# Gated cross-attention with a one-of-eight expert layer: x is loaded a second time already turned, and the row buffers are regrouped

## The edit

The host lays out a second copy of x with the features on partitions, and the kernel loads 112 columns of each of its four feature quarters for each batch, beside the rows (224 KB and 229 KB). VectorE subtracts the tokens' means from that copy for all four quarters; TensorE spreads the means over the partitions with one transpose of a broadcast column into PSUM. The four transposes of normalized x and the ScalarE pass that normalized the rows are gone. The factor 1/std moves into the scale and the bias of the softmax's exponential, with the 1/sqrt(512) folded in. The rows of x have eight slots instead of four, and the new rows are written in place instead of into two slots of their own; the store of a batch no longer holds back the residual add two batches later, but the load of x into its slot. The context of batch i+4 is asked for once batch i has been read out, not behind the store of its new rows. The loops are unrolled by eight instead of four, and the rows of expert tiles are gathered five tiles ahead instead of four. The rank product moves behind the first third of the readout.

```diff
-        x_sb = sb("x_sb", [P, 4, D])
+        x_sb = sb("x_sb", [P, 8, D])
-        xn = sb("xn", [S, D])
-        xnT_full = sb("xnT_full", [P, SE])
+        xc = sb("xc", [P, KC, SE])
+        xnT_full = xc[:, KS, :]
-        x2 = sb("x2", [S, 2, D])
+        x2 = x_sb[0:S, :, :]
...
+        xT_sb = rn[:, :, 0:KC * S]
...
+        mean_ps = small_ps[:, 0:S]
...
-            def load(j):
-                sp.dma_start(x_sb[0:S, j.slot(4), :], x_rows[bass.ds(j.times(S), S), :]).then_inc(x_ld[j.slot(4)], 16)
+            def load_x(j):
+                sp.dma_start(x_sb[0:S, j.slot(8), :], x_rows[bass.ds(j.times(S), S), :]).then_inc(x_ld[j.slot(8)], 16)
+
+            def load_turned(j):
+                sp.dma_start(xT_sb[:, j.slot(2), :], x_turned[bass.ds(j.times(P), P), :]).then_inc(xT_ld[j.slot(2)], 16)
...
+            def next_turned(n):
+                sp.wait_ge(xc_ok, n.times(1, 2))
+                load_turned(n.plus(3))
...
             def keep(i):
                 sp.wait_ge(x2_ok, i.times(1, 1))
-                sp.dma_start(mid[bass.ds(i.times(S), S), :], x2[:, i.slot(2), :]).then_inc(mid_st[i.slot(2)], 16)
-
-            def batch(i):
-                next_w(i)
-                keep(i)
-                load(i.plus(4))
+                sp.dma_start(mid[bass.ds(i.times(S), S), :], x2[:, i.slot(8), :]).then_inc(mid_st[i.slot(8)], 16)
+
+            def next_x(n):
+                if n.at_least(3):
+                    sp.wait_ge(mid_st[n.plus(-3).slot(8)], n.plus(-3).rounds(8) * 16 + 16)
+                load_x(n.plus(5))
+
+            def next_w(n):
+                sp.wait_ge(w_lo_ok, n.times(1, 1))
+                load_w(n.plus(2))
+
+            def next_ctx(n):
+                sp.wait_ge(read_mm, n.times(1, 1))
+                load_ctx(n.plus(4))
+
+            def batch(n):
+                next_turned(n)
+                if n.plus(5).within(B):
+                    next_x(n)
+                if n.at_least(1):
+                    keep(n.plus(-1))
+                next_w(n)
+                next_ctx(n)
...
             def stats1(j):
 
                 a = j.slot(2)
-                if j.at_least(2):
-                    pool.wait_ge(xn_ok, j.times(1, -1))
+                if j.at_least(4):
+                    pool.wait_ge(pr_ok, j.times(1, -3))
                 pool.wait_ge(mv1_ok, j.times(1, 1))
                 pool.tensor_tensor(ve1[:, a, 0:1], mv1[:, a, 1:2], eps[0:S, :], ALU.add).then_inc(ve1_ok, 1)
-                pool.tensor_tensor(ve1[:, a, 1:2], mv1[:, a, 0:1], minus[0:S, :], ALU.mult).then_inc(ve1_ok, 1)
                 pool.wait_ge(ve1_ok, j.times(2, 1))
-                pool.tensor_tensor(ln1[:, a, 0:1], ve1[:, a, 0:1], half[0:S, :], ALU.pow).then_inc(rs1_ok, 1)
+                pool.tensor_tensor(ve1[:, a, 1:2], ve1[:, a, 0:1], dim[0:S, :], ALU.mult).then_inc(ve1_ok, 1)
                 pool.wait_ge(ve1_ok, j.times(2, 2))
-                pool.wait_ge(rs1_ok, j.times(1, 1))
-                pool.tensor_tensor(ln1[:, a, 1:2], ve1[:, a, 1:2], ln1[:, a, 0:1], ALU.mult).then_inc(nm1_ok, 1)
-
-                if j.at_least(4):
-                    pool.wait_ge(lgx_ok, j.times(1, -3))
-                pool.tensor_tensor(std1[:, j.slot(4), :], ve1[:, a, 0:1], ln1[:, a, 0:1], ALU.mult).then_inc(std_ok, 1)
+                pool.tensor_tensor(rs1[:, j.slot(4):j.slot(4) + 1], ve1[:, a, 1:2], half[0:S, :], ALU.pow).then_inc(rs1_ok, 1)
...
             def gather(t):
-                b = t.slot(4)
+                b = t.slot(8)
                 now = gathering.number(t)
-                if t.at_least(4):
-                    pool.wait_ge(y_ok, now - 4)
-                elif t.at == 0:
-                    for s in range(2):
-                        pool.wait_ge(mid_st[s], 16 * (SNAP // 2))
-                if not t.at_least(4):
-                    pool.wait_ge(x2_ok, B - 3 + t.at)
+                if t.at_least(8):
+                    pool.wait_ge(y_ok, now - 8)
+                else:
+                    pool.wait_ge(mid_st[b], 16 * (B // 8))
                 pool.wait_ge(take_ok, now)
                 gathering.begin(t)
...
-                if i.plus(4).within(TILES):
-                    gather(i.plus(4))
+                if i.plus(5).within(TILES):
+                    gather(i.plus(5))
...
-                act.activation(pr[0:S, :], score_ps[a][0:S, 0:M], ACT.Exp, bias=nbias[:, a:a + 1], scale=SCALE,
+                act.activation(pr[0:S, :], score_ps[a][0:S, 0:M], ACT.Exp, bias=nbias[:, a:a + 1], scale=rs1[:, j.slot(4):j.slot(4) + 1],
...
-            def turned_x(j):
-                act.wait_ge(xnT_mm, j.times(1, 1))
+            def high_x(j):
+                act.wait_ge(xc_ok, j.times(1, 1))
                 if j.at_least(1):
                     act.wait_ge(score_mm, j.times(1))
-                act.activation(xnT_hi[:, :, 0:S], xT_ps[:, 0:KS * S].rearrange("p (k s) -> p k s", k=KS),
-                               ACT.Copy).then_inc(xnT_hi_ok, 1)
-
-            def apply1(j):
-                a = j.slot(2)
-                act.wait_ge(nm1_ok, j.times(1, 1))
-                if j.at_least(1):
-                    act.wait_ge(xnT_mm, j.times(1))
-                act.activation(xn[:, :], x_sb[0:S, j.slot(4), :], ACT.Identity, bias=ln1[:, a, 1:2],
-                               scale=ln1[:, a, 0:1]).then_inc(xn_ok, 1)
+                act.activation(xnT_hi[:, :, 0:S], xc[:, 0:KS, 0:S], ACT.Copy).then_inc(xnT_hi_ok, 1)
...
             def residual(j):
 
                 a = j.slot(2)
-                if j.at_least(2):
-                    dve.wait_ge(mid_st[a], j.rounds(2) * 16)
                 dve.wait_ge(rscale_ok, j.times(1, 1))
                 dve.wait_ge(read_mm, j.times(1, 1))
-                dve.scalar_tensor_tensor(x2[:, a, :], read_ps, rscale[:, a:a + 1], x_sb[0:S, j.slot(4), :],
+                dve.scalar_tensor_tensor(x2[:, j.slot(8), :], read_ps, rscale[:, a:a + 1], x_sb[0:S, j.slot(8), :],
                                          ALU.mult, ALU.add).then_inc(x2_ok, 1)
...
             def x_logits(j):
 
-                dve.wait_ge(std_ok, j.times(1, 1))
-                dve.tensor_scalar(lgx[:, j.slot(2), :], score_ps[j.slot(2)][0:S, ME:MG], std1[:, j.slot(4), :], None, ALU.mult
-                                  ).then_inc(lgx_ok, 1)
+                dve.tensor_copy(lgx[:, j.slot(2), :], score_ps[j.slot(2)][0:S, ME:MG]).then_inc(lgx_ok, 1)
...
                 dve.wait_ge(max_ok, j.times(1, 1))
                 if j.at_least(2):
                     dve.wait_ge(pr_ok, j.times(1, -1))
-                dve.tensor_scalar(nbias[:, a:a + 1], nmax[:, a:a + 1], SCALE, None, ALU.mult).then_inc(nbias_ok, 1)
+                dve.wait_ge(rs1_ok, j.times(1, 1))
+                dve.tensor_scalar(nbias[:, a:a + 1], nmax[:, a:a + 1], rs1[:, j.slot(4):j.slot(4) + 1], None, ALU.mult
+                                  ).then_inc(nbias_ok, 1)
...
             def aggregate1(j):
                 a = j.slot(2)
                 now = aggregating1.number(j)
                 if j.at_least(2):
-                    dve.wait_ge(nm1_ok, j.times(1, -1))
+                    dve.wait_ge(ve1_ok, j.times(2, -2))
+                    dve.wait_ge(mean_mm, j.times(1, -1))
                 dve.wait_ge(st1_ok, now)
                 aggregating1.begin(j)
                 dve.bn_aggr(mv1[:, a, :], st1[:, a, :]).then_inc(mv1_ok, 1)
...
                 if soon.within(B):
+                    centre(soon)
                     low_part(soon, 0)
                     low_part(soon, 1)
                 if gated.within(B):
                     place(gated)
                 if soon.within(B):
-                    turned_x(soon)
+                    low_x(soon)
                     low_part(soon, 2)
...
+            def centre(j):
+
+                dve.wait_ge(mean_mm, j.times(1, 1))
+                if j.at_least(1):
+                    dve.wait_ge(xnT_ok, j.times(1))
+                    dve.wait_ge(score_mm, j.times(1))
+                dve.wait_ge(xT_ld[j.slot(2)], j.rounds(2) * 16 + 16)
+                dve.tensor_tensor(xc[:, :, 0:S], xT_sb[:, j.slot(2), :].rearrange("p (k s) -> p k s", k=KC),
+                                  mean_ps.rearrange("p (k s) -> p k s", k=1).to_broadcast([P, KC, S]), ALU.subtract
+                                  ).then_inc(xc_ok, 1)
+
+            def low_x(j):
 
                 dve.wait_ge(xnT_hi_ok, j.times(1, 1))
-                dve.tensor_tensor(xnT_lo[:, :, 0:S], xT_ps[:, 0:KS * S].rearrange("p (k s) -> p k s", k=KS),
-                                  xnT_hi[:, :, 0:S].bitcast(F32), ALU.subtract).then_inc(xnT_ok, 1)
+                dve.tensor_tensor(xnT_lo[:, :, 0:S], xc[:, 0:KS, 0:S], xnT_hi[:, :, 0:S].bitcast(F32), ALU.subtract
+                                  ).then_inc(xnT_ok, 1)
...
-            def x_turn(j):
-                pe.wait_ge(xn_ok, j.times(1, 1))
-
-                for k in range(KC):
```

(126 more changed lines are left out.)

65 lines of the change are left out of this document (28 added, 37 removed).

## The computation

```python
def _layernorm(x, axis=-1, eps=1e-05):
    m = jnp.mean(x, axis=axis, keepdims=True)
    v = jnp.var(x, axis=axis, keepdims=True)
    return (x - m) / jnp.sqrt(v + eps)
...
        scores = jnp.einsum('bsd,bmd->bsm', hidden_states, memory_tokens) * scale
...
        attn = jax.nn.softmax(scores, axis=-1)
        readout = jnp.einsum('bsm,bmd->bsd', attn, memory_tokens)
...
        logits = jnp.einsum('bsh,he->bse', x, Wg)
        probs = jax.nn.softmax(logits, axis=-1)
        idx = jnp.argmax(probs, axis=-1)
...
    x = x + jnp.tanh(g_xattn[0]) * _L0_xattn_ref(_layernorm(x, axis=-1), ctx_2048, mask_BxS2_bk0)
    x = x + jnp.tanh(g_ffn[0]) * _L0_ffn_ref(_layernorm(x, axis=-1), L0_ffn_Wg, L0_ffn_W, L0_ffn_b)
```

## Baseline

| | before |
|---|---|
| time, median of 3 | 383.19 us (382.82 to 386.82) |
| span of the profiled execution (its own time isn't recorded apart from this) | 381.2 us |
| TensorE (PE) busy | 355.9 us, 93% |
| VectorE (DVE) busy | 301.6 us, 79% |
| ScalarE (ACT) busy | 222.1 us, 58% |
| GpSimd (POOL) busy | 226.7 us, 59% |
| mean granted TensorE clock | 0.988 |
| moved by DMA | 67.65 MB, mean 177 GB/s |
| chain that ended last | PE 73%, DVE 11%, DMA 5%, issue 4% |

### Profiler output for the unedited kernel

How to read it: one execution, slowest core, us unless ns; L and a number is a source line. 1 busy time by engine, 2 the same in 40 slices (tenths; PEclk the granted TensorE clock), 3 DMA queues, 4 the chain that set the end, 5 groups by cost and what they waited for, 6 DMA issues and landing times.

```text
span 381.2 us, 9645 instructions
## 1 busy us (share of the span) xinstructions
PE 355.9 (93%) x2052; PEld 300.4 (79%) x2053; DVE 301.6 (79%) x1087; ACT 222.1 (58%) x520; POOL 226.7 (59%) x482
## 2 busy tenths in 40 slices
PE   7799999999999999999999899887899999999980
PEld 7688888888888888888878788665677888878860
DVE  3668889898898898988989999868677677777750
ACT  3577777777767767767766667532433444444410
POOL 5254765666666667566556567747566566667630
PEclk9999999999999999999999999999999999999995
DMA  7958788877989988978876776954645444444400
GB/s 215 269 135 239 183 194 233 205 195 211 219 196 181 239 195 191 253 178 205 235 190 159 193 211 155 252 126 112 166 139 155 150 149 147 133 148 149 161 29 0
DMA packets 31442, 67.65 MB, mean 177 GB/s; under 512 B 10578, under 2 KB 11094, under 8 KB 31416
## 3 DMA queue, kind: packets, MB, share of 16 engines
q1 hardware_dynamic: 24600, 50.74, 53.1%
q0 software_dynamic: 6624, 16.58, 14.4%
q10 hardware_dynamic: 192, 0.03, 0.1%
HBM read 52.06 MB, written 17.10 MB: 181 GB/s over the span
## 4 chain that ended last, share of the span: by engine, by line
PE 73%; DVE 11%; DMA 5%; issue 4%; ACT 2%; POOL 1%; DVEq 1%; SPq 1%; POOLq 0%; ACTq 0%
PE read_both L1205 11%; PE read_both L1206 10%; PE ctx_ps L1142 9%; PE score_ps L1240 6%; PE score_ps L1242 6%; PE score_ps L1241 6%; PE score_ps L1171 5%; PE score_ps L1166 4%; PE score_ps L1167 4%; PE score_ps L1168 4%; PE ctx_ps L1226 3%; PE prob_ps L1151 3%; PE prob_ps L1180 2%; DVE ctxT_lo L993 2%; DMA x_sb<-mid_rows,take 2%
## 5 line engine op out<-in xcount | busy, mean ns | idle before, releaser
L1205 PE MATMUL read_both<-ctx_sb,turned 125*112 125x264 f32 x192 | 61.2, 400 | 2.2 <-issue 1.8
L1240 PE MATMUL score_ps<-w_hi,ctxT_hi 128*128 x140 | 58.5, 418 | 0.1
L993 DVE TENSOR_TENSOR ctxT_lo<-ctx_ps,ctxT_hi 128x375 fp32r<-128x375 f32 x95 | 48.8, 542 | 11.7 <-ACT ctxT_hi L642 11.6
L1206 PE MATMUL read_both<-ctx_sb,turned 125*112 125x256 f32 x192 | 57.1, 379 | 0.0
L536 POOL DMA_INDIRECT token_list<-pay,pos x32 | 32.2, 1007 | 41.8 <-DVE pos L913 40.4
L1242 PE MATMUL score_ps<-w_lo,ctxT_hi 128*128 x140 | 55.2, 395 | 0.0
L1241 PE MATMUL score_ps<-w_hi,ctxT_lo 128*128 x140 | 55.1, 393 | 0.0
L1142 PE MATMUL ctx_ps<-ident,ctx_sb 125*128 125x125 f32 x378 | 51.3, 271 | 2.3 <-DMA ctx_sb<-in_ctx 1.2
L603 POOL DMA_INDIRECT x_sb<-mid_rows,take x35 | 34.6, 988 | 30.3 <-DVE ctx_sb L953 15.4
L612 POOL DMA_INDIRECT out_rows<-ctx_sb,put x35 | 39.4, 1125 | 17.1 <-issue 9.5
L651 ACT ACTIVATE rn<-x_sb,li 128x512 f32<-128x512 f32 x35 | 28.5, 815 | 34.7 <-DMA x_sb<-mid_rows,take 34.7
(11 more groups left out here) (147 smaller groups left out, 820.2 us busy)
## 6 DMA issues: line engine op xcount, KB each, us to landing
ctx_sb<-in_ctx SPq DMA_DIRECT2D x32, 682.5 KB
w_raw<-in_L_ffn_W SPq DMA_DIRECT2D x32, 256.0 KB, 4.7
x_sb<-in_x SPq DMA_DIRECT2D x32, 224.0 KB, 4.1
mid_rows<-x SPq DMA_DIRECT2D x32, 224.0 KB, 2.9
ctx_sb<-in_ctx SPq DMA_DIRECT2D x32, 79.2 KB
ctx_sb<-in_L_ffn_b SPq DMA_DIRECT2D x8, 256.0 KB, 5.8
li<-token_list SPq DMA_DIRECT2D x35, 2.0 KB, 2.1
x_sb<-mid_rows,take POOLq DMA_INDIRECT x35, 3.4
```

What stands on the lines that cost most here:

```text
L993: dve.tensor_tensor(ctxT_lo[:, k, 0:M], ctx_ps(j, k)[:, 0:M], ctxT_hi[:, k, 0:M].bitcast(F32), ALU.subtract).then_inc(ctxT_ok, 1)
L1205: pe.matmul(read_a, weight, values[:, 0:E + HALF], start=(c == 0), stop=(c == MC - 1))
L1206: last = pe.matmul(read_b, weight, values[:, E + HALF:], start=(c == 0), stop=(c == MC - 1))
L1240: pe.matmul(y_ps[a][:, :], hi, w_hi[:, chunk], start=(k == 0), stop=False)
```

## On the chip

The edit cost 1.6% of the run time.

The changed kernel took 390.53 us (median of 4 runs, 387.63 to 392.48), the kernel before 383.88 us (median of the 4 runs beside it, 382.82 to 386.82). The ratio is 1.016, with a 95% interval of 1.011 to 1.020: slower by 1.6%. The profiled execution took 392.48 us, its span is 390.7 us, 9.5 us above the 381.2 us before.

A forecast was written before the change was run, and what follows sets the result against it. VectorE and its hand-offs were to take over from TensorE as the limit. From 383.2 us, minus 4.5 (steady batches), minus 1.5 (tiles), plus 0.5 (start), gave about 377.7 us, range 371 to 385 us.

The forecast's parts named there:

- the steady batches: Steady part of the batch loop: a batch falls from 7.23 to about 7.05 us, 4.5 us over 28 batches.
- the tiles: Change to the expert tiles, TensorE idle 6.7 of 50 us: eight row slots and earlier gathers take back 1 to 2 us.
- the start: Start of the kernel: the added load costs half a microsecond.
- full DMA engines: Batch loop: 229 KB more a batch fills them, batch 7.35 us, end near 387 us; slower by over 1% had 0.13.
- take over as the limit: Steady batch: VectorE goes from 6.6 to about 6.9 us and with its hand-offs limits the batch at about 7.05 us.
- the price of the four transposes: TensorE in each batch: loses 0.55 us of x transposes, gains about 0.13 us for the mean, 0.4 us free.

## Review

### Why the prediction was wrong

**The main cause: the loop of eight.** The prediction was 377.7 us, a gain of 4.5 us in the steady batches, 1.5 us at the tiles and a loss of 0.5 us at the start; measured were 390.5 us against 383.9. The diff doubled the unrolling of the loops, and the sum had no term for it. At the one jump back in the batch loop, batch 16 took 16.64 us instead of 7.2, 9.4 us more, of a span that grew by 9.5 us. That the loop is the cause is shown from both sides: with the unrolling by eight alone, in the kernel before, the same batch took 14.19 us (in one profile; the total, 1.010 of the kernel before, 0.998 to 1.022, decides nothing). With the batch loop of the changed kernel written out it took 7.14 us, and the kernel fell to 0.984 of the kernel before (0.977 to 0.991). The profile hints at what a jump needs here: from 90 to 200 us the kernel before fetched one packet of instructions although it jumped back at every fourth batch, so its body must have stayed with the engines. For the body of eight they fetched 13 packets, and VectorE stood still for 3.9 us at the jump and 3.1 us soon after it (for 4.1 us, once, with the unrolling alone). That these were waits for code is inferred, as no view names what VectorE waited for; that the loop of eight made them is shown.

The Trainium skill, "Runtime: NRT & Kernel Launch", section "Instruction fetch mechanics", says that instructions are prefetched in sequence only, and that a taken branch to a target outside the small window that is held has to fetch it by DMA before execution goes on. The traces agree with it in kind: no long batch in straight code, none at the jumps of the short body (7.28 to 7.33 us instead of 7.23), 3.9 to 4.1 us of standstill at the jump of the long one. By that rule the loop of eight should have had a term in the sum.

**Some two fifths of the cost is the clock.** Of the 9.4 us TensorE idled 5.5. After the first 3 us of idling its granted clock stood at 0.50 to 0.51, 1.2 instead of 2.4 GHz, for the next 10 us; the 7.5 us of work in them make up about 3.8 us of the cost (an estimate: half of 7.5).

**The rival that was named, full DMA engines, was not it.** The prediction gave 387 us for the case that 229 KB more a batch fill the DMA engines and the context arrives late. The 7.35 us a batch of that case does not come out of its own rows either: 210 GB/s at a share of 0.86 makes 244 GB/s for full engines, and 229 KB on the 1.5 MB of a batch of 7.23 us take 7.2 us at that (an estimate). The engines were indeed full (share 0.96 and 1.00 in two windows of the loop), and the steady batch did not suffer: most took 7.19 to 7.25 us in the loop with the whole copy and 7.18 to 7.25 with an eighth of it, and the changed kernel with its batch loop written out won 1.6% at a share of 0.99. Nor did the hole go with the load: with an eighth of the turned copy the batch at the jump still took 15.57 us. A time near the rival's came from another mechanism. What the transfers add is smaller: with an eighth of the copy the kernel took 387.5 us, 1.000 of the kernel before where the changed one took 1.016, about 6 us across two chips, of which 1.1 us lie in the long batch and 1.1 in the last six batches.

**The steady batch gained 0.09 us, not 0.15 to 0.2, and VectorE was not what held it.** It went from 7.23 to 7.14 us ahead of the loop and written out, and to mostly 7.19 to 7.25 within the loop of eight. The forecast had VectorE, at 6.9 us of work a batch, take over as the limit. Its work came out at 6.8 us, but with 0.31 us a batch less centring on it the written-out batch stayed at 7.14 us. The step that failed here is the price of the four transposes, from which the forecast had 0.4 us free on TensorE. 0.55 us was their busy time, and TensorE's matmuls overlap. What a group occupies is read from start to start, here in the timeline of the kernel before:

```profile
150.28 0.81 PE L1142 MATMUL ctx_ps<-ident,ctx_sb 125*128 125x125 f32 x6
150.92 0.17 PE L1191 MATMUL small_ps<-acc,ones_bf 128*112 128x8 bf16 x1
...
151.06 0.70 PE L1205 MATMUL read_both<-ctx_sb,turned 125*112 125x264 f32 x2
...
152.03 0.55 PE L1151 MATMUL prob_ps<-ident,xn 112*128 112x112 f32 x4
152.42 0.81 PE L1142 MATMUL ctx_ps<-ident,ctx_sb 125*128 125x125 f32 x6
153.06 0.61 PE L1205 MATMUL read_both<-ctx_sb,turned 125*112 125x264 f32 x2
```

and in that of the changed kernel, written out:

```profile
147.29 0.26 PE L1186 MATMUL small_ps<-ident,mv 112*128 112x112 f32 x1
147.39 0.50 PE L1211 MATMUL prob_ps<-ident,pr 120*125 120x120 f32 x3
147.72 0.81 PE L1173 MATMUL ctx_ps<-ident,ctx_sb 125*128 125x125 f32 x6
148.51 0.70 PE L1238 MATMUL read_both<-ctx_sb,turned 125*112 125x264 f32 x2
...
149.48 0.17 PE L1224 MATMUL small_ps<-acc,ones_bf 128*112 128x8 bf16 x1
...
149.56 0.91 PE L1173 MATMUL ctx_ps<-ident,ctx_sb 125*128 125x125 f32 x6
150.30 0.61 PE L1238 MATMUL read_both<-ctx_sb,turned 125*112 125x264 f32 x2
```

The transposes of x held TensorE for 152.42 - 152.03 = 0.39 us, and the mean's takes 147.39 - 147.29 = 0.10: 0.29 us were free, not 0.4. Of these the moved rank product and what follows it seem to take back 0.2. Before, its 0.14 us (150.92 to 151.06) stood where TensorE would else have waited for ScalarE's turned weights: from the context's transposes to the readout it is 0.78 us before and 0.79 us after, without it. Behind the readout it costs its 0.08 us in full, and the context's transposes after it take 0.74 instead of 0.64 us to the next matmul. -0.39 + 0.10 + 0.01 + 0.08 + 0.10 is -0.10, and the batches show -0.09. This account is read from two traces and not tested: the product wasn't put back in a run, and why the context's transposes take 0.10 us more is open.

**The tiles gained 3.4 us, more than the 1 to 2 forecast.** From the first tile's transposes to the last 119.7 us passed instead of 123.1. From 240 us on TensorE of the kernel before waited 5.2 us in five waits for normalized rows, which wait for the gathers; in the changed kernel, from 253 us on, that wait is not there at all. The term was mis-sized. In one profile each, the five kernels with eight slots and rows gathered five tiles ahead took 118.1 to 121.2 us for this stretch, the three with four slots 123.1, 125.1 (with loops by eight alone) and 128.9 (with the batch loop written out), so the gain does not come from the unrolling; slots and earlier gathers weren't tested apart.

**The start** was given a loss of 0.5 us. The third mask matmul came at 28.1 us instead of 26.5, but between 25.4 and 28.1 us in the four kernels made from the changed one, which start in the same way, so the runs neither bear the term out nor refute it.

What stays open: why the kernel before with its batch loop written out takes 5.8 us more over its tiles (1.007 of the kernel before in all), what the full DMA engines cost outside the jump, and why VectorE's second standstill was shorter, 1.8 us, with an eighth of the turned copy. None touches the main cause.

### What to carry to other kernels

Unrolling is a cost term of its own. When slots double and the loop has to be unrolled to match, ask whether the engines still hold the body at the jump back: count the packets of the instruction queue over a stretch of the loop, and if they no longer vanish, write the loop out or keep the body short. Writing out pays only then: it took about 3% off the changed kernel and added 0.7% to the kernel before. Price what leaves TensorE by start-to-start times in the timeline, not by busy time, and before moving a small product ask which wait it was filling.

### What the runs showed of the hardware

- At the one jump back over a body of eight batches VectorE stood still for 3.9, 4.0 and 4.1 us in three kernels, and one batch took 16.64, 15.57 and 14.19 us. Straight code fetched as many packets (13 in 110 us), and its steady batches took 7.14 to 7.16 us, but for one of 7.42.
- TensorE was idle 3.0 of 4.5 us before its granted clock fell from 1.00 to 0.51. It idled 2.4 of the next 4.5 us, and the clock then stood at 0.50 for another 5.5 us, in which TensorE was busy nearly all the time (5.44 us).
- A DMA share of 0.99 to 1.00 over 85 us, at 242 GB/s, did not slow a batch by itself: they took 7.14 us, as they did at a share of 0.88 with an eighth of the turned copy.
